# Turning a block's maxima one step later in the softmax steps of a fused attention and FFN kernel

## The edit

An `mt` unit that would stand in a step among the `max` units goes into the list of things put off by one visit, where the `ot` units go too. It comes right behind the next `pv`, one step later, and behind an `ot` or `tt` that falls due at the same visit. The turnings of blocks 0 and 1 stand ahead of the steps and keep their place, so 12 of 16 move.

```diff
             elif what == "max" and ahead:
-                ev.append(ahead.pop(0))
+                ev.append(turned_later(ahead.pop(0)))
             elif what == "pv" and len(waiting) > LAG:
                 q2, h2, k2 = waiting.pop(0)
                 ev.append(("pv", q2, h2, k2))
                 ev += after(q2, h2, k2)
-        ev += ahead
+        ev += [turned_later(u) for u in ahead]
...
+def turned_later(u):
+
+    return ("late", 1, u) if u[1] == "mt" else u
```

## The computation

```python
qkv = hidden_states @ Wqkv                      # 32 query heads, one key and one value head, d = 16
scores = jnp.einsum('bqhd,bkd->bhqk', q, k) * scale
scores = jnp.where(causal, scores + alibi, NEG_INF)
probs = jax.nn.softmax(scores, axis=-1)
attn = jnp.einsum('bhqk,bkd->bqhd', probs, v).reshape(B, S, H)
return attn @ Wo
```

## Baseline

| | before |
|---|---|
| time, median of 3 (lowest, highest) | 1075.72 us (1074.92, 1083.41) |
| profiled execution: its time; its span | 1075.98 us; 1074.2 us |
| TensorE busy (weight loads beside it) | 910.3 us, 85% (492.4 us) |
| VectorE busy | 605.3 us, 56% |
| ScalarE busy | 452.5 us, 42% |
| chain that ended last: TensorE, issue, VectorE, ScalarE | 64%, 11%, 10%, 10% |
| moved maxima, DMA from issue to landing (median) | 1.9 us |

### Profiler output for the unedited kernel

How to read it: one execution, slowest core, us unless ns; L and a number is a source line. 1 busy time by engine, 2 the same in 40 slices (tenths; PEclk the granted TensorE clock), 3 DMA queues, 4 the chain that set the end, 5 groups by cost and what they waited for, 6 DMA issues and landing times.

```text
span 1074.2 us, 14019 instructions
## 1 busy us (share of the span) xinstructions
PE 910.3 (85%) x5663; PEld 492.4 (46%) x5663; DVE 605.3 (56%) x885; ACT 452.5 (42%) x548; POOL 118.6 (11%) x165
## 2 busy tenths in 40 slices
PE   2799988888988888898896997887888888889976
PEld 2676745443333333353564775444333333334434
DVE  4433525587668858823354234548676877683414
ACT  1234222034554655566432422211454555656641
POOL 4521111100000000010322212010000000002010
PEclk9899979879999999999897999996999999998997
DMA  8000005440022000002010000362200400000001
GB/s 243 1 1 1 1 1 92 67 68 15 2 35 46 2 2 1 2 1 79 1 52 27 1 1 1 59 99 42 42 2 11 70 2 1 2 1 3 20 20 39
DMA packets 36729, 31.01 MB, mean 29 GB/s; under 512 B 9765, under 2 KB 31281, under 8 KB 36602
## 3 DMA queue, kind: packets, MB, share of 16 engines
q1 hardware_dynamic: 30464, 25.71, 12.5%
q10 hardware_dynamic: 6202, 4.42, 1.5%
HBM read 8.61 MB, written 4.19 MB: 12 GB/s over the span
## 4 chain that ended last, share of the span: by engine, by line
PE 64%; issue 11%; DVE 10%; ACT 10%; POOL 2%; ACTq 1%; DMA 1%; POOLq 0%; DVEq 0%
PE aux L871 13%; PE pair L1015 10%; ACT pb L824 7%; PE pair L916 6%; PE aux L1041 5%; PE aux L857 5%; PE pair L949 5%; PE pair L982 4%; DVE nmx L1244 3%; PE pair L957 3%; PE pair L907 2%; PE pair L925 2%; PE aux L1031 2%; DVE mx L1244 2%; PE pair L1024 1%
## 5 line engine op out<-in xcount | busy, mean ns | idle before, releaser
L824 ACT ACTIVATE pb<-pair 128x1024 f32<-128x1024 f32 x288 | 287.2, 1026 | 258.5 <-PE pair L1015 161.5
L1244 DVE TENSOR_REDUCE mx<-pair 128x2 f32<-128x1024 f32 (+3 forms) x216 | 244.0, 1181 | 42.7 <-PE pair L982 31.8
L1015 PE MATMUL pair<-qs,kst_all 64*128 64x512 f32 x576 | 138.5, 501 | 32.0 <-ACT pb L824 31.6
L871 PE MATMUL aux<-pb,vb 128*32 128x512 f32 x1152 | 160.0, 627 | 0.1
L982 PE MATMUL pair<-kst_all,qs 64*128 64x512 f32 (+3 forms) x768 | 145.6, 426 | 7.4 <-DVE nmx L1244 3.2
L1015 PEld LDWEIGHTS pair<-qs,kst_all 64*128 64x128 f32 x576 | 53.4, 192 | 137.1 <-ACT pb L824 70.3
L1244 DVE TENSOR_REDUCE nmx<-pair 128x2 f32<-128x768 f32 (+3 forms) x88 | 93.8, 1122 | 11.7 <-PE pair L993 11.4
L661 POOL TENSOR_TENSOR rstd<-ve,neghalf 128x4 f32<-128x4 f32 x16 | 16.2, 1015 | 746.1 <-DVE ve L1112 746.1
L982 PEld LDWEIGHTS pair<-kst_all,qs 64*128 64x128 f32 x768 | 72.5, 201 | 40.3 <-DVE mx L1244 20.1
L916 PE MATMUL pair<-work,xnT 128*128 128x512 f32 (+1 forms) x192 | 75.2, 537 | 5.6 <-DVE work L1158 5.3
L857 PE MATMUL aux<-work 128*128 128x128 f32 x576 | 69.1, 281 | 6.8 <-issue 6.8
(11 more groups left out here) (142 smaller groups left out, 904.8 us busy)
## 6 DMA issues: line engine op xcount, KB each, us to landing
qs<-qT_hi SPq DMA_DIRECT2D x128, 64.0 KB, 2.4
x<-in_L_attn_a_x_dram SPq DMA_DIRECT2D x8, 512.0 KB, 3.8
qs<-narrow SPq DMA_DIRECT2D x32, 128.0 KB, 4.3
out_dram<-x SPq DMA_DIRECT2D x8, 512.0 KB, 2.8
qs<-q_early SPq DMA_DIRECT2D x32, 64.0 KB, 2.4
qs<-h_split SPq DMA_DIRECT2D x32, 64.0 KB, 2.4
signs<-in_L_ffn_weight_dram ACTq DMA_DIRECT2D x1, 1024.0 KB, 7.3
wqkv<-in_L_attn_b_Wqkv_dram ACTq DMA_DIRECT2D x8, 128.0 KB, 5.3
```

Source lines behind the costliest of these rows:

```text
L824: eng.activation(pb[:, n % NPB, :, :], bank[:, :, :], ACT.Exp).then_inc(act_took, 1)
L871: mm = eng.matmul(aux[0][j * QR:(j + 1) * QR, :], vb[:, kt, :], pb[:, exp_index[u["k"]] % NPB, i, :], start=(kt == 0), stop=(kt == qt), ti ...
L1015: mm = eng.matmul(bank[:, i, :], kst[qt // 2][mine, kt * P:(kt + 1) * P], qs[mine, qt // 2 % NQS, g:g + GQ, qt % 2 * P:(qt % 2 + 1) * P], ...
L1244: eng.tensor_reduce(o, bank[:, :, 0:n * w].rearrange("p j (a w) -> p j a w", a=n), AX.X, ALU.max, negate=True).then_inc(dve_took, 1)
```

## Forecast, written ahead of the run

TensorE's ordered list was taken to pace the softmax steps. Blocks 4, 6 and 7 save 9 us, blocks 3 and 5 4 us, block 2 nothing: 13 us, of which 11 kept, giving 1064.5 us, range 1059 to 1072.

## On the chip

The kernel now needs 1.3% less time.

| | before | change |
|---|---|---|
| time, median of 15 (lowest, highest) | 1079.13 us (1074.92, 1084.66) | 1062.78 us (1059.77, 1074.69) |
| ratio, 95% interval | | 0.9866 [0.9835, 0.9896] |
| profiled execution: its time; its span | 1075.98 us; 1074.2 us | 1068.91 us; 1067.1 us |
| the steps, both batches | 610.0 us | 597.0 us |

The ratio lies at the quotient of the two means (0.9866) and not of the two medians (0.9848); it means 14.5 us (11 to 18). "The steps" are read from each timeline: from the start of block 1's turning to the end of the last product with Wo, summed over the two batches. They got 13.0 us shorter in the one profiled execution of each kernel. The rest of the span, where the code is the same, took 464.2 us in the one profile and 470.1 us in the other, which is why the profiled executions lie only 7 us apart.

The account below looks back on a forecast made before the run.

Parts of the forecast that it names:

- TensorE sets the pace of the steps: Softmax steps: TensorE works through one ordered list, and what it waits for delays all after; 16 turnings stop it 34.6 us.
- The rival: Steps: VectorE paces, saving given back at next maxima, six turnings behind ot or tt cost 1.4 us each; 1084 us.
- 1.5 us for a turning that nothing else holds up: Blocks 4, 6 and 7, six turnings: one exp unit and one visit fill about 1.5 us of each wait; 9 us.
- 1 us for blocks 3 and 5, nothing for block 2: Turnings behind ot or tt in one PSUM bank: four save 4 us; block 2's VectorE also has another maximum first.
- takes back 2 of the 13 us: Steps following a turning: ScalarE is nearly as busy as TensorE, so 11 of the 13 us are kept.
- the shorter lead suffices: Lead to the first exp unit needing the moved maxima shrinks about 1.5 us, and was expected to suffice.

## Looking back

### Why the prediction was right

The prediction was that moving 12 of the 16 turnings saves 13 us, of which 11 stay: 1064.5 us, with a range of 1059 to 1072. The change took 1062.78 us, 14.5 us less than before (11 to 18 by the interval). The forecast went by the median of before over 3 runs, 1075.72 us, which less 11 is 1064.7; over 15 runs that median is 1079.13, so the saving was 3.5 us larger than forecast while the time came out 1.7 us away.

**The main cause:** TensorE no longer stands still for as long in its ordered list for maxima that VectorE is still reducing. Its waits at the 12 moved turnings fell from 24.5 to 7.2 us. That acts in two ways: some 8 us are the time that the moved turnings save at equal clock, and 5.6 us are TensorE's clock, which no longer falls to half behind them. With these waits taken away altogether, and the order of all work as it was, the kernel was 23 us faster.

A stretch, in what follows, is the time from one block's products with Wo to the next block's; each of six in a batch holds one moved turning. Savings by block are differences of such stretches at equal clock, against the kernel with no turning moved and its waits filled with transposes that nobody reads.

- *That TensorE sets the pace of the steps and keeps what it gains* held in the main. The rival, that VectorE paces them and the time is given back, would have left the kernel without the waits where it was. Of the 23 us that this kernel gained, about 17 are left when the clock's 5.6 are taken off, for 24.5 us of wait; so about a third was given back. Nor is it a matter of feeding ScalarE early: with the exp unit in the gap but the visit still behind the turning, only 4.4 us were gained.
- *1.5 us for a turning that nothing else holds up* (blocks 4, 6 and 7, 9 us in all) held for block 4 alone: 1.5 us at equal clock in both batches. (The rows from which the 1.5 us was read have a visit of 1.22 us, which takes 1.07 at full clock.) Block 6 saved 1.0 us in one batch and 0.2 in the other. Block 7 saved nothing: the layer norm that VectorE makes right behind its maxima came no earlier, and TensorE waited 1.82 us for it where it had not waited before. So this term was 4.2 us instead of 9.
- *1 us for blocks 3 and 5, nothing for block 2, because the turning waits for an output turned in the same single bank*: 0.9, 1.0 and 0.1 us were measured, 4.0 us in both batches, with waits of 0.7 to 0.8 us for the bank.
- *That ScalarE, nearly as busy as TensorE behind a turning, takes back 2 of the 13 us* was right in kind. In the 6 us behind each moved turning of before it was busy 2.7 to 4.9 us and TensorE 5.9 to 6.0, so it was not nearly as busy; but TensorE's waits for it grew from 31.6 to 36.2 us, and by 4.2 us against the kernel with the waits filled. It took back twice what was reckoned, and the savings by block above are what is left after it.
- *That the shorter lead suffices* held but for one place: in batch 0 the first exp unit of block 6 waits 0.75 us for the moved maxima. They need four DMAs, whose issues are rows of 0.5 to 0.6 us, while the landing comes 1.9 us behind an issue (median), so the lead has to be counted to the landing. The Trainium skill, Perfetto Trace Analysis, section "Per-instruction lifecycle: what the profiler-reported window actually captures", says that a DMA instruction's row does not hold the movement of the data; the trace agrees.
- *What the prediction left out* is TensorE's clock. Behind five of the 12 waits of before, the granted clock fell from 1.00 to 0.50 (2.4 to 1.2 GHz), after TensorE had been idle for 2.0 to 2.3 us, and a visit in such a fall took 1.93 us instead of 1.07. Behind the waits that the change leaves at the moved turnings, 0.81 us at most, it did not fall. Filling the old waits with transposes that nobody reads, with no turning moved, made the kernel 5.6 us faster and removed every such fall; stretches in which the clock had not fallen before changed by 0.1 us at most. The Trainium skill, TensorE: Matmul & The Clock Gate, section "Part 1: The HAM clock gate", has half rate as the default that activity lifts, with 1.2 and 2.4 GHz as the two states; the two levels in the trace agree.

So the sum came out for reasons that partly offset, and that is in part luck: some 8 us of waits (4.2 + 4.0) where 13 were reckoned and 11 kept, and 5.6 us of clock that had not been reckoned at all. The clock is also why the change can't be split: moved for blocks 4, 6 and 7 alone it brought 2.9 us, for blocks 2, 3 and 5 alone nothing that could be measured in the whole time, since behind the turnings that stay the clock still falls, in three and in four places where it was five. With the remaining waits filled, the parts brought 8.7 and 8.4 us, and beyond the filling's 5.6 they add up to the change within the intervals.

### What to carry to other kernels

When an in-order engine waits in its list for something only just started, put work between the two that is due anyway; price the gain by what that work fills, and then look at the next wait behind it, on every engine whose list the unit also stands in. One step later was right here and two steps were worth nothing, because block 7's turning then fell behind a layer norm in VectorE's list. And where the waiting engine is TensorE, a wait can cost more than its length: try filling it, which tells the wait from the clock in one run.

### What the runs showed of the hardware that was not expected

- A single wait of TensorE amid dense work can be followed by a fall of its clock to half, and the length of the wait alone does not say when. Of the 12 waits of before, 1.65 to 2.30 us long, five were; the same turning with the same wait to a hundredth of a microsecond (block 4, 2.03 us) fell in one batch and not in the other. With the turning moved behind one exp unit only, the clock fell behind a wait of 0.89 us; with the waits filled, it did not fall behind waits of 0.54 to 1.18 us. A fall cost 1.4 to 1.6 us in the stretches of blocks 3 to 5.
- Adding 96 useless transposes made the kernel faster by 5.6 us.
- At equal clock the stretches of blocks 3 to 5 repeat to 0.1 us between the two batches, while whole times of one kernel spread over 10 to 15 us; stretches cut at fixed pieces of work told apart what the ratios could not.
